# Two graph layers: source logits by block transpose and DMA, projections in a row, alpha products and rounding moved

**Trace summary.** How to read it: one execution, slowest core, us unless ns; L and a number is a source line. 1 busy time by engine, 2 the same in 40 slices (tenths; PEclk the granted TensorE clock), 3 DMA queues, 4 the chain that set the end, 5 groups by cost and what they waited for, 6 DMA issues and landing times.

```text
span 631.2 us, 12195 instructions
## 1 busy us (share of the span) xinstructions
PE 617.6 (98%) x4254; PEld 573.8 (91%) x4254; DVE 535.4 (85%) x1374; ACT 314.1 (50%) x648; POOL 363.2 (58%) x457
## 2 busy tenths in 40 slices
PE   7999999999999999999999999999999999999995
PEld 6898999999999999999999999999999999999984
DVE  6689888897989889798897888888788897888886
ACT  3554364555536545364554536545364554636534
POOL 3647274683837648284683737648284683834742
PEclk9999999999999999999999999999999999999998
DMA  8601201304031040400304022040400404020001
GB/s 273 219 35 62 74 0 43 126 2 167 2 110 58 1 168 2 166 3 32 137 1 168 1 88 82 2 168 1 159 9 19 150 1 167 2 79 22 35 1 68
DMA packets 12494, 45.74 MB, mean 72 GB/s; under 512 B 1552, under 2 KB 3600, under 8 KB 10384
## 3 DMA queue, kind: packets, MB, share of 16 engines
q1 hardware_dynamic: 11744, 44.18, 19.5%
q10 hardware_dynamic: 688, 0.79, 0.3%
HBM read 36.57 MB, written 8.39 MB: 71 GB/s over the span
## 4 chain that ended last, share of the span: by engine, by line
PE 88%; DVE 6%; DMA 1%; ACT 1%; POOL 1%; issue 1%; SPq 1%; POOLq 0%; DVEq 0%; ACTq 0%
PE bank L339 40%; PE bank L383 13%; PE bank L307 7%; PE bank L385 7%; PE bank L328 4%; PE bank L323 4%; PE bank L324 4%; PE bank L456 2%; PE bank L459 2%; PE bank L455 2%; PE bank L443 2%; DVE p_lo L721 1%; DMA xt<-in_x_t_dram 1%; DVE shared L777 1%; PE bank L396 1%
## 5 line engine op out<-in xcount | busy, mean ns | idle before, releaser
L339 PE MATMUL bank<-y_hi,alpha_hi 128*128 128x256 f32 (+1 forms) x512 | 144.8, 283 | 1.0 <-POOL alpha_lo L1089 0.7
L339 PE MATMUL bank<-y_hi,alpha_lo 128*128 128x256 f32 (+1 forms) x512 | 144.6, 282 | 0.0
L339 PE MATMUL bank<-y_lo,alpha_hi 128*128 128x256 f32 x512 | 144.2, 282 | 0.0
L1033 POOL TENSOR_SCALAR var<-mv 128x2 f32<-128x2 f32 x64 | 18.7, 293 | 174.3 <-DVE mv L874 158.5
L339 PEld LDWEIGHTS bank<-y_hi,alpha_hi 128*128 128x128 f32 x512 | 97.4, 190 | 2.9 <-DVE y_lo L721 0.9
L339 PEld LDWEIGHTS bank<-y_hi,alpha_lo 128*128 128x128 f32 x512 | 97.1, 190 | 0.6
L339 PEld LDWEIGHTS bank<-y_lo,alpha_hi 128*128 128x128 f32 x512 | 97.4, 190 | 0.0
L1089 POOL TENSOR_TENSOR alpha_lo<-alpha,alpha_hi 128x512 fp32r<-128x512 f32 x60 | 92.9, 1549 | 5.0
L607 ACT ACTIVATE xw<-bank 128x256 f32<-128x256 f32 x64 | 24.5, 382 | 120.2 <-PE bank L383 118.3
L339 PE MATMUL bank<-v_hi,p_hi 128*128 128x258 f32 x256 | 74.8, 292 | 0.2 <-DVE p_lo L721 0.2
L339 PE MATMUL bank<-v_hi,p_lo 128*128 128x258 f32 x256 | 72.4, 283 | 0.0
(11 more groups left out here) (132 smaller groups left out, 1802.6 us busy)
## 6 DMA issues: line engine op xcount, KB each, us to landing
adj_sb<-in_adj_t_dram SPq DMA_DIRECT2D x16, 1024.0 KB, 6.1
x_sb<-in_x_dram SPq DMA_DIRECT2D x16, 512.0 KB, 4.9
xt<-in_x_t_dram SPq DMA_DIRECT2D x15, 512.0 KB, 7.2
out_dram<-shared SPq DMA_DIRECT2D x15, 512.0 KB, 2.9
shared<-in_w_all_dram ACTq DMA_DIRECT2D x2, 256.0 KB, 4.2
xt<-in_x_t_dram SPq DMA_DIRECT2D x2, 256.0 KB, 3.5
out_dram<-shared SPq DMA_DIRECT2D x2, 256.0 KB, 2.4
x_bv<-in_bk_dram SPq DMA_DIRECT2D x1, 384.0 KB, 7.2
```

The costliest lines, as they stand in the source:

```text
L339: last = pe.matmul(dst[:, 0:y.shape[-1]], a[:, j, nodes(t)], y[:, j, :], start=(j == 0 and n == 0), stop=(j == T - 1 and n == 2))
```

**Timings so far.**

| what | value |
|---|---|
| time, median of 3 runs | 632.97 us (632.61 to 634.95) |
| the profiled execution: its own time, span of its trace | 632.94 us, 631.2 us |
| TensorE matmuls busy | 617.6 us, 98% of the span |
| VectorE busy | 535.4 us, 85% |
| GpSimd busy | 363.2 us, 58% |
| ScalarE busy | 314.1 us, 50% |
| granted TensorE clock | 0.997 of full speed |
| DMA | 45.74 MB, mean 72 GB/s |
| chain that ended last | TensorE 88%, VectorE 6%, others about 1% each |

**Computes.**

```python
# L0
Xw = X @ Wv + bv
sj = Xw @ aw[:d, 0]                 # one logit per source node
si = Xw @ aw[d:, 0]                 # the other logit
e = leaky_relu(sj[:, None, :] + si[:, :, None] + ab[0], negative_slope=0.2)
alpha = A * exp(e)
transition = alpha / (sum(alpha, axis=-1, keepdims=True) + 1e-12)
for k in range(3):
    H = H + Xk @ Wk[k] + bk[k]
    Xk = einsum('bij,bjd->bid', transition, Xk)
x = layernorm(x + relu(H))
# L1
query, keyt, value = x @ Wq.T + bq, x @ Wk.T + bk, x @ Wv.T + bv
weight = adj * exp(einsum('bqd,bkd->bqk', query, keyt))
weight = weight / sum(weight, axis=2, keepdims=True)
x = layernorm(x + einsum('bqk,bkd->bqd', weight, value))
```

**Change tried.** For the graphs 2 to 15, the column of logits is no longer transposed on TensorE. VectorE turns it by 32x32 blocks into `si_blocks`; ScalarE's DMA queue writes one row of each block to a line in DRAM and reads that line back, broadcast to all partitions, as `si_row` in SBUF. The leaky ReLU reads `si_row` in place of the PSUM bank. The four projection tiles run in a row ahead of ty1, and the transposes of x1 come behind the third `pv` product, not the second. ScalarE computes all four leaky and exponential tiles ahead of the rounding of the transposed x1, and rounds two of the four alpha tiles, which GpSimd did. VectorE multiplies alpha tiles 0 and 1 by the adjacency earlier. The load of the adjacency is issued ahead of the output store.

```diff
+    SI_FIRST = 2
+    ACT_ROUNDED = 2
...
+        si_blocks = sb("si_blocks", [P, T, 32])
+        si_row = sb("si_row", [P, N])
+        si_dram = nc.dram_tensor("si_line", (1, N), f32, kind="Internal").ap()
...
+            def si_by_dma(self, k):
+                return SI_FIRST <= self.it + k < B
...
@@ SyncE, step @@
                     wait(sp, r_ready, at.tile(0, T - 1))
                     load_x(at.slot(2), at.graph(2))
+                    wait(sp, p_ready, at.tile(0, T - 1))
+                    load_adj(at.slot(2), at.graph(2))
...
-                if at.live(0) and at.live(2):
-                    wait(sp, p_ready, at.tile(0, T - 1))
-                    load_adj(at.slot(2), at.graph(2))
@@ TensorE, scores and step @@
-                    if t == 2 and at.live(1):
+                    if t == 2 and at.live(1) and not at.si_by_dma(1):
                         wait(pe, leaky_ready, at.done(1))
...
-                xw(at, (0, 1, 2))
+                xw(at, range(T))
                 for t in range(T):
                     ty1(at, t)
-                xw(at, (3,))
                 pv(at, 0)
-                si_rows(at)
                 pv(at, 1)
+                pv(at, 2)
                 x1_transposes(at)
-                pv(at, 2)
                 pv(at, 3)
                 g_product(at)
                 v_product(at)
@@ ScalarE, step @@
+                    xw_tile(3)
+                if at.si_by_dma(2):
+                    wait(act, si_blocks_ready, at.si_count(2))
+                    wait(act, leaky_ready, at.done(1))
+                    act.dma_start(si_dram.rearrange("o (t b r) -> (o b) t r", t=T, b=4),
+                                  si_blocks[0:P:32, :, :]).then_inc(si_stored, 16)
...
-                if at.live(0) and at.live(2):
-                    xw_tile(3)
...
+                        if t == 0 and at.si_by_dma(2):
+                            wait(act, si_loaded, 16 * at.si_count(2))
...
+                        si = si_row if at.si_by_dma(2) else SI
+                        act.activation(alpha[:, t, :], si[:, :], ACT.Prelu, bias=u0[:, s2, t, D:D + 1],
                                        alpha=NEG_SLOPE).then_inc(leaky_ready, 1)
...
+                def round_alpha(t):
+                    if at.live(2):
+                        wait(act, alpha_ready, at.tile(2, t))
+                        wait(act, ty1_done, at.done(0))
+                        act.activation(alpha_hi[:, s2, t, :], alpha[:, t, :], ACT.Copy).then_inc(alpha_hi_ready, 1)
...
+                if at.si_by_dma(2):
+                    wait(act, si_stored, 16 * at.si_count(2))
+                    act.dma_start(si_row[:, :], si_dram.to_broadcast([P, N])).then_inc(si_loaded, 16)
                 if at.live(0):
                     leaky(0)
+                    exp_alpha(0)
                     leaky(1)
-                    exp_alpha(0)
+                    exp_alpha(1)
+                    leaky(2)
+                    exp_alpha(2)
+                    leaky(3)
+                    exp_alpha(3)
                 if at.live(1):
                     for c in range(C):
                         wait(act, x1t_done, at.chunk(1, c))
...
+                if at.live(0):
+                    for t in range(ACT_ROUNDED):
+                        round_alpha(t)
                 if at.live(1):
                     g_tiles()
@@ VectorE, step @@
-                    xw_steps(at, (0, 1) if at.is_step(-1) else (0, 1, 2))
+                    xw_steps(at, (0, 1) if at.is_step(-1) else range(T))
+                    if at.si_by_dma(2):
+                        wait(dve, u0_ready, at.done(2))
+                        if at.si_count(2) > 1:
+                            wait(dve, si_loaded, 16 * at.si_count(1))
+                        column = u0[:, s2, :, D + 1:D + 2]
+                        dve.transpose(si_blocks[:, :, :], column.to_broadcast([P, T, 32])).then_inc(si_blocks_ready, 1)
...
                     norm0(1)
-                    if at.live(0) and at.live(2):
-                        xw_steps(at, (3,))
+                    if early_mul:
+                        a_mul(0)
                     norm0(2)
                     norm0(3)
...
+                if early_mul:
+                    a_mul(1)
                 inverse1(2)
...
@@ GpSimd, alpha_split @@
+                if t >= ACT_ROUNDED:
+                    wait(pool, alpha_ready, at.tile(1, t))
+                    wait(pool, ty1_done, at.done(-1))
+                    pool.sem_inc(passed, 1)
+                    hi(alpha_hi[:, at.slot(1), t, :], alpha[:, t, :]).then_inc(alpha_hi_ready, 1)
```

More of the change, by code:

```diff
@@ L150, in gnn_two_layer_kernel @@
         out_stored = sem("out_stored")
+        si_blocks_ready, si_loaded = sem("si_blocks_ready"), sem("si_loaded")
+        si_stored = sem("si_stored")
         consts_made = sem("consts_made")
@@ L212, in loads, with si_count @@
                 return 16 * ((self.it + k) // 2 + 1)
+            def si_by_dma(self, k):
+                return SI_FIRST <= self.it + k < B
+            def si_count(self, k):
+                return self.it + k - SI_FIRST + 1
             def stores(self, k):
@@ L615, in step @@
                     xw_tile(2)
-                    if not at.live(0):
-                        xw_tile(3)
+                    xw_tile(3)
[4 more added lines that the diff above has]
+                                  si_blocks[0:P:32, :, :]).then_inc(si_stored, 16)
                 if at.live(-1):
@@ L641, in leaky @@
                     if at.live(2):
-                        if t == 0:
+                        if t == 0 and at.si_by_dma(2):
+                            wait(act, si_loaded, 16 * at.si_count(2))
+                        elif t == 0:
                             wait(act, si_done, at.done(2))
                         wait(act, alpha_lo_ready, at.tile(1, t))
-                        act.activation(alpha[:, t, :], SI[:, :], ACT.Prelu, bias=u0[:, s2, t, D:D + 1],
+                        si = si_row if at.si_by_dma(2) else SI
+                        act.activation(alpha[:, t, :], si[:, :], ACT.Prelu, bias=u0[:, s2, t, D:D + 1],
                                        alpha=NEG_SLOPE).then_inc(leaky_ready, 1)
@@ L674, in step @@
                     exp_alpha(1)
-                leaky(2)
-                if not at.is_step(-2):
+                if at.is_step(-1):
+                    leaky(2)
                     exp_alpha(1)
-                else:
+                    leaky(3)
+                    exp_alpha(2)
+                elif at.is_step(-2):
+                    leaky(2)
                     exp_alpha(2)
                     odd_alpha_hi(1)
-                leaky(3)
-                if not at.is_step(-2):
-                    exp_alpha(2)
+                    leaky(3)
+                if at.live(0):
+                    for t in range(ACT_ROUNDED):
+                        round_alpha(t)
                 if at.live(1):
                     g_tiles()
-                exp_alpha(3)
+                if not at.live(0):
+                    exp_alpha(3)
+                    if at.is_step(-1):
+                        for t in range(ACT_ROUNDED):
+                            round_alpha(t)
                 if at.is_step(-2):
@@ L913, in odd_alpha_lo @@
                     split_lo(alpha_lo[:, s2, t, :], alpha[:, t, :], alpha_hi[:, s2, t, :]).then_inc(odd_alpha_split, 1)
+                early_mul = at.live(0) and at.live(2)
                 h_sum(0)
@@ L958, in step @@
                 residual1(2)
-                a_mul(0)
+                if not early_mul:
+                    a_mul(0)
                 mean_var1(1)
@@ L962, in step @@
                 inverse1(3)
-                a_mul(1)
+                a_mul(2 if early_mul else 1)
                 residual1(3)
@@ L971, in step @@
                                                  ALU.add, ALU.subtract).then_inc(g_lo_ready, T // C)
-                a_mul(2)
+                if not early_mul:
+                    a_mul(2)
                 if at.is_step(-2):
```

**After the run.** Change in run time: +3.7%.

The changed kernel takes 656.39 us (median of 4 runs, 654.69 to 660.41) against 633.87 us: a ratio of 1.0373 (95% interval 1.035 to 1.0396), slower by 22.5 us where 6 us less was forecast.

The account below looks back on a forecast made before the run. TensorE, busy 98% of the span, was taken as the bound; removing its transposes in graphs 2 to 15 saves 14 x 0.44 = 6.2 us, with nothing added for the moves, giving 627.0 us, range 625.6 to 630.0.

Parts of the forecast that it names:

- What leaves TensorE shortens the run.: On TensorE, graphs 2 to 15: four 128-column transposes fewer per graph, 0.44 us each graph, save 6.2 us in all.
- The way over DRAM: Source logits via VectorE transpose and two DMA legs of 2.4 us: row back at 303.7, against 304.90 before.
- ScalarE's eight steps: Four leaky and four exponential operations on ScalarE, about 0.6 us each, end at 308.6, before rounding the transposed x1.
- The strongest way to slower: DMA legs of 4.9 us, not 2.4: row 5.0 us later, 64 us lost, about 691 us; slower by over 0.5%: 0.10.
- only changes place: On TensorE: the fourth projection tile (2.11 us) and third pv product move, products otherwise the same in number and size.
- wait for nothing: On VectorE: the earlier alpha products would have no wait if the row of logits is on time.
- The rounding lies in ScalarE's idle half: The rounding moved from GpSimd to ScalarE was said to fall where ScalarE is idle; no size given.

**Why the prediction was wrong.**

- **"What leaves TensorE shortens the run."** This held for the profile of the kernel before and not for the changed order. With the logits put back on TensorE and everything else as changed, the profiled step is the same 39.73 us, because TensorE waits for VectorE in either. By the times the kernel without the DMA was slower (660.75 us against 656.39), so the removal gave back some 4 of the 6 us, and no trace shows where.
- **The way over DRAM was right in its sum, partly by luck.** The row of logits came 6.37 us behind the last projection (median); 6.45 had been reckoned, from two landings of 2.4 us and at most 1.43 + 0.2 us ahead of them. The parts were 1.28 us to the store's issue, 1.63 for the store and 3.46 for the broadcast: the third was over its estimate by 1.1 us, and the first two were under theirs by as much. ScalarE's eight steps ended 11.56 us behind the projections in the step shown (11.35 forecast). The strongest way to slower, a DMA round trip of twice the length, did not happen, and without any DMA the kernel took 660.75 us.
- **The step that failed: the moves were taken as free.** The prediction said that the fourth projection tile "only changes place" and that the earlier alpha products "wait for nothing". They do wait for little, but others wait for them. Two moves meet behind the end of ty1, the second hop of the diffusion. There TensorE used to have the fourth projection tile, 2.11 us, and the logits' transposes ahead of the third tile of the V product (the value projection), which therefore started 13.34 us after ty1; without a wait it now starts at 10.9. VectorE's list up to the fourth residual of the attention layer, which frees that tile's PSUM bank, took 11.39 us; in the changed order it takes 10.80 with the alpha products where they were, and just fits. With the products moved forward it takes 12.76: three of them stand ahead of that residual where two stood, as tile 2's product moved up too. TensorE's step went from 37.99 to 39.73 us (medians), and the 13 middle steps lost 20.9 us of the 27.1 by which the profiled execution grew.
- **The main cause is shown.** The place of the alpha products ahead of the attention residuals on VectorE makes TensorE wait at the V product. With the products put back and all the rest as changed the kernel took 639.2 us in place of 656.4; with only the second and third put back, 641.5; with just the fourth residual swapped ahead of the third product, 643.0, and the 13.1 us of TensorE waits at V were gone.
- **Why the list grew by so much is only read, not tested.** The three products ahead of the residual took 0.69, 1.46 and 1.53 us (medians of ten steps); the two that stand there with the products put back took 0.68 and 0.67. So the longer second and third, which overlap with GpSimd's alpha splits, weigh more than the third product's own 0.68 us. No run took the overlap away and left the order.
- **One of the two shown waits was not a loss of its own.** The first product, in a gap in which VectorE waited for GpSimd's inverse deviation, slowed that very computation (variance 0.75 us in place of 0.22), and the two normalised tiles behind it then ran beside GpSimd's rounding (1.43 us in place of 0.74). So the transposes of x1 waited 6.1 us in all. With that product put behind the norm the transposes waited 0.4 us and V 19.8, and the time was 658.0. As long as VectorE's list sets the step, the wait only shows at another place. Once the swap of residual and product had removed the wait at V, the transposes still waited 5.5 us, and the step was 38.65 us.
- **"The rounding lies in ScalarE's idle half"** was too simple at the start of the pipeline. In the first full step TensorE waits 0.4 and then 2.1 us for alpha splits, in the changed kernel and in each of the five variants that kept the rounding on ScalarE; the kernel before waited 0.7 us there, once. GpSimd had idled 3.73 us for the rounded tile. Behind the 2.1 us of idle time TensorE's granted clock was 0.50 of full speed, its lower level of 1.2 GHz, from 60.4 to 63.7 us, and its products followed each other by 0.21 us in place of 0.12, which cost another 1.5 us. Four of the five variants show this too; the one with only the first alpha product early does not. The rounding alone was not tried.
- **What stays open.** With the alpha products put back, the kernel is still 6.7 us over the one before. Its profiled execution is 4.8 us longer: 2.8 us in the first full step, 1.2 in the 13 middle steps, 1.2 in the step behind these, and 0.4 us less ahead of them. In the middle steps it loses 0.36 us a step at ty2, the first hop of the diffusion, to GpSimd's last split, most of the 0.44 us that the transposes had taken. The projection row with the later transposes of x1, alone in the kernel before, cost 11.9 us, and there too the split ended later than ty2 wanted it. How far the moved rounding and the order of the loads each add was not separated.

**What to carry to other kernels.**

When an engine is busy for 98% of the span, ask of each move what the engine's own work had been covering: reckon, from a common event, when each buffer comes free on the other engines and when it is wanted, for the order before and the order after. Work put into a gap of another in-order engine is only free if everything behind it on that list has slack; a residual or a copy that frees a PSUM bank goes ahead of work that is wanted a stage later. If removing one wait leaves the time where it was, look for the same wait farther down before naming two causes.

**What the runs showed of the hardware.**

A VectorE product of two SBUF tiles took 0.68 us alone and 1.46 us when it began 0.37 us into a GpSimd split: that split ended at 327.80, and the product at 328.34, 0.54 us later. The next product, begun 0.49 us into the next split, ended 0.55 us behind it. So they look held until GpSimd was done, not slowed throughout. The Trainium skill, page "SBUF — State Buffer", section "Who interferes with whom", says that a VectorE instruction with two SBUF inputs contends with a GpSimd instruction that reads SBUF, and that the one which comes second is blocked; the trace agrees with these numbers. In the other direction GpSimd's 128x2 variance took 0.75 us beside an alpha product and 0.22 us without, and two normalised tiles took 1.43 us beside GpSimd's rounding of `xt`, 0.74 us without.

TensorE's busy time rose by 6.0 us, from 617.6 to 623.6, although 56 transposes were gone. The records of pipelined matmuls overlap (0.28 us long, 0.12 us apart), and behind each wait one of them stands alone; some also ran at the lower clock. So busy time does not tell how much work an engine had.
